# A recommendation tower on one core: two blocks cut otherwise, and another order of work in the first and the last tiles

**Profile.** One profiled execution on the slowest core, in us unless ns is written; L12 is line 12 of the kernel. 1 busy time (PEld: TensorE's weight loads), 2 busy tenths in 40 slices (PEclk: granted clock), 3 DMA queues, 4 the chain that ended last, 5 costly groups with the idle time before them and its releaser, 6 DMA issues.

```text
span 409.5 us, 12612 instructions
## 1 busy us (share of the span) xinstructions
PE 346.1 (85%) x5732; PEld 296.1 (72%) x5732; DVE 215.4 (53%) x171; ACT 130.9 (32%) x233; POOL 267.5 (65%) x288
## 2 busy tenths in 40 slices
PE   0877879999999999999999899999999924788426
PEld 0876867888888788787888688988887723577325
DVE  5898499896656466794668257753540110011001
ACT  3667431151424251423323341424152310304100
POOL 6777777777777777777777777777777777400000
PEclk9989899999999999999999999999999985989658
DMA  7966345163125312352216221441262253130030
GB/s 200 240 159 137 100 123 159 56 132 94 53 67 128 97 55 66 72 147 58 69 54 145 75 70 54 105 117 55 72 132 91 59 128 95 42 65 0 5 57 1
DMA packets 44996, 37.21 MB, mean 91 GB/s; under 512 B 33467, under 2 KB 38661, under 8 KB 44943
## 3 DMA queue, kind: packets, MB, share of 16 engines
q1 hardware_dynamic: 34308, 17.78, 19.0%
q0 software_dynamic: 8960, 18.37, 16.2%
q10 hardware_dynamic: 1675, 0.26, 0.4%
HBM read 30.19 MB, written 6.20 MB: 89 GB/s over the span
## 4 chain that ended last, share of the span: by engine, by line
PE 74%; DVE 8%; DMA 7%; issue 6%; SPq 2%; ACT 2%; ACTq 0%; DVEq 0%
PE featP L570 15%; PE featP L571 15%; PE workP L600 13%; PE workP L621 12%; PE workP L628 7%; PE featP L583 6%; DVE onehot L415 5%; PE workP L617 4%; DMA scratch<-gram 3%; DMA zT<-scratch 2%; DVE hot_lo L430 2%; PE idsP L543 2%; DMA embT<-table 1%; SPq L260 1%; SPq L269 1%
## 5 line engine op out<-in xcount | busy, mean ns | idle before, releaser
L344 POOL DMA_INDIRECT rows<-table,idx_all x280 | 266.6, 952 | 86.5 <-issue 82.3
L415 DVE TENSOR_TENSOR onehot<-idsP,rowid 125x1536 fp32r<-125x1536 f32 (+4 forms) x105 | 177.7, 1743 | 21.0 <-PE featP L571 19.8
L570 PE MATMUL featP<-onehot,hot_hi 125*128 125x512 f32 (+2 forms) x370 | 136.0, 374 | 12.6 <-DVE hot_lo L430 6.6
L571 PE MATMUL featP<-onehot,hot_lo 125*128 125x512 f32 (+2 forms) x370 | 132.2, 364 | 0.0
L570 PEld LDWEIGHTS featP<-onehot,hot_hi 125*128 125x128 f32 x370 | 71.7, 194 | 23.6 <-DVE hot_lo L430 7.1
L571 PEld LDWEIGHTS featP<-onehot,hot_lo 125*128 125x128 f32 x370 | 71.8, 194 | 7.4
L621 PE MATMUL workP<-zT,w_sb 126*128 126x256 f32 (+1 forms) x216 | 53.5, 389 | 21.8 <-DMA zT<-scratch 21.8
L600 PE MATMUL workP<-embT 128*32 128x27 f32 x4096 | 56.2, 198 | 17.9 <-issue 12.6
L600 PEld LDWEIGHTS workP<-embT 128*32 128x32 f32 x4096 | 47.1, 113 | 31.3 <-issue 29.1
L621 PEld LDWEIGHTS workP<-zT,w_sb 126*128 126x128 f32 x216 | 42.1, 214 | 28.5 <-DMA zT<-scratch 23.2
L350 DVE COPY gram<-workP 128x432 f32<-128x432 f32 x16 | 9.7, 607 | 98.1 <-PE workP L600 93.2
(11 more groups left out here) (31 smaller groups left out, 95.9 us busy)
## 6 DMA issues: line engine op xcount, KB each, us to landing
scratch<-gram SPq DMA_DIRECT2D x28, 189.0 KB
rows<-table,idx_all POOLq DMA_INDIRECT x280
zT<-scratch SPq DMA_DIRECT2D x21, 126.0 KB
embT<-table SPq DMA_DIRECT2D x3, 560.0 KB
w_sb<-table SPq DMA_DIRECT2D x2, 560.0 KB
w_sb<-w SPq DMA_DIRECT2D x1, 1024.0 KB
w_sb<-table SPq DMA_DIRECT2D x2, 448.0 KB
h1T<-table SPq DMA_DIRECT2D x2, 448.0 KB
```

The costliest lines, as they stand in the source:

```text
L344: nc.gpsimd.indirect_dma_start(rows[:, slot, m, :], None, tables[(COLD + HOT)[GROUP * g + m]], bass.IndirectOffsetOnAxis(ap=idx_all[:, k, ...
L415: nc.vector.tensor_tensor(onehot[:, j % 3, 0:hi - lo, 0:cols], idsP[0:HP, p % 2, 0:cols].unsqueeze(1).to_broadcast([HP, hi - lo, cols]), r ...
L570: nc.tensor.matmul(acc, hot_hi[n][:, c, :], columns, start=c == 0, stop=False)
L571: last = nc.tensor.matmul(acc, hot_lo[n][:, c, :], columns, start=False, stop=c == CUT[n] - 1)
```

**Timings so far.**

- time, median of 3: 415.02 us (412.59 to 415.11)
- profiled execution, its own time: 411.35 us
- its span: 409.5 us
- TensorE matmuls busy: 346.1 us, 85% of the span
- VectorE / ScalarE busy: 215.4 us, 53% / 130.9 us, 32%
- GpSimd busy: 267.5 us, 65%: 280 indirect DMAs
- mean granted TensorE clock: 0.946 of full speed

**Reference program.**

```python
import jax
import jax.numpy as jnp
...
    def _L0_rec_ref(bottom_output, embeddings):
        NUM_FEATURES = 27
        _TRIU_I, _TRIU_J = np.triu_indices(NUM_FEATURES, k=1)
        all_emb = jnp.concatenate([bottom_output[:, None, :], embeddings], axis=1)
        gram = jnp.einsum('bfd,bgd->bfg', all_emb, all_emb)
        return gram[:, _TRIU_I, _TRIU_J]
    e = jnp.stack([tbl_0[ids[:, 0]], tbl_1[ids[:, 1]], tbl_2[ids[:, 2]],
...
        tbl_25[ids[:, 25]]], axis=1)
    z = _L0_rec_ref(r_bottom_output, e)
    z = z.reshape(z.shape[0], -1)
    h = jnp.concatenate([z, r_bottom_output], axis=1)
    h = jnp.maximum(h @ W_top1 + b_top1, 0.0)
    h = jnp.maximum(h @ W_top2 + b_top2, 0.0)
    y = h @ W_top3
    return y
```

**Patch.**

- `EXTRA` of tiles 14 and 15 goes from 2 to 1: four hot tables (numbers 4 to 7 of `HOT`) are no longer gathered there, which is 8 indirect DMAs and two turns fewer. `STARTS` gives them a block of tiles 14 and 15 instead: four more picks of 256 columns (two tables of 8 row groups, two of 10).
- `LOADED` puts the tables 8, 9 and 7, whose first blocks have two tiles, ahead of 4, 5 and 6, with three; one staging place moves from `h1T` to `hotT`. Two picks of three tiles that stood in window 1 go between and behind the gram units of tile 0.
- The last two windows have a list of their own. The turns and grams of tiles 14 and 15 come first, with `hidden2` and `y` of chunk 5 and `hidden1` of chunk 6 among them; the rest of chunk 6 and all of chunks 7 and 8 come behind the last gram.
- For that, the last chunk's `zT` and bottom columns get halves of buffers of their own, and the waits follow.
- On TensorE the signal of a finished step is issued where its last matmul is; the tower becomes three functions.

```diff
 HP = 125
-EVEN_A, EVEN_B = [0, 3, 7, 11], [0, 2, 5, 9, 13]
+HOT = [9, 2, 21, 4, 22, 7, 8, 24, 12, 13]
 ODD_A, ODD_B = [2, 4, 8, 12], [2, 6, 10]
-HOT = [9, 2, 21, 4, 22, 7, 8, 24, 12, 13]
-STARTS = [ODD_A, ODD_A, ODD_B, ODD_B, EVEN_A, EVEN_A, EVEN_A, [0, 2, 6, 10], EVEN_B, EVEN_B]
+EVEN_A, EVEN_B = [0, 3, 7, 11, 14], [0, 2, 5, 9, 13]
+STARTS = [ODD_A, ODD_A, ODD_B, ODD_B, EVEN_A, EVEN_A, EVEN_A, [0, 2, 6, 10, 14], EVEN_B, EVEN_B]
...
-EXTRA = {0: 1, 1: 1, 14: 2, 15: 2}
+EXTRA = {0: 1, 1: 1, 14: 1, 15: 1}
...
-LOADED = [5, 6, 8, 4, 7, 9, 0, 1, 2, 3]
-RAW_AT = ["E0", "E1", "E2", "W2", "H1", "GR", "W2", "W1", "H1", "W1"]
+LOADED = [8, 9, 7, 4, 5, 6, 0, 1, 2, 3]
...
-LATER = sorted([b for b in blocks() if b[1] > 0], key=lambda b: b[1])
+LATER = sorted([b for b in blocks() if b[1] > 0], key=lambda b: (b[1], LOADED.index(b[0])))
...
+def part(c):
+
+    at = P if c == LAST else 0
+    return (c - 1 if c == LAST else c) % 2, slice(at, at + P * len(CHUNKS[c]))
...
-               "GR": gram[0:HP, :, :].rearrange("p j g -> p (j g)")}
+               "GR": gram[0:HP, :, :].rearrange("p j g -> p (j g)"),
+               "HT": hotT[0:HP, 0:GROUP, :].rearrange("p n b -> p (n b)")}
...
@@ -179,56 +188,65 @@
         def tower_steps(t):
 
             steps = []
-            for c, tiles in enumerate(CHUNKS):
-                if len(tiles) == 2 and t == tiles[-1] + 1:
+            for c, tiles in enumerate(CHUNKS[:LAST - 2]):
+                if t == tiles[-1] + 1:
                     steps += [("hidden1", c, 0)]
-                if len(tiles) == 2 and t == tiles[-1] + 2:
-                    steps += [("hidden1", c, 1), ("hidden2", c, 0), ("y", c, 0)]
-                if len(tiles) == 1 and t == tiles[0] + 1:
-                    steps += [("hidden1", c, 0), ("hidden1", c, 1), ("hidden2", c, 0), ("y", c, 0)]
+                if t == tiles[-1] + 2:
+                    steps += [("hidden1", c, 1)] + ([("hidden2", c, 0), ("y", c, 0)] if c < LAST - 3 else [])
             return steps
 
+        def turns(t):
+            return [("turn", t, g) for g in range(NGROUP + EXTRA.get(t, 0))]
+
+        def picks_from(t):
+            return [("pick", p, 0) for p in range(NPICK) if PICKS[p][1] == t]
+
         def window(t):
 
-            picks = [("pick", p, 0) for p in range(NPICK) if PICKS[p][1] == t + 1]
+            picks = [x for x in picks_from(t + 1) if t != 1 or x not in picks_from(2)[:2]]
+            tower = tower_steps(t)
+            late = [x for x in tower if x[0] == "y"]
+            tower = [x for x in tower if x[0] != "y"]
             steps = []
-            tower = tower_steps(t)
             if t % 2 == 0:
                 steps = picks + tower
             else:
                 while picks or tower:
                     steps += picks[:1] + tower[:1]
                     picks, tower = picks[1:], tower[1:]
-            turns = [("turn", t, g) for g in range(NGROUP + EXTRA.get(t, 0))]
-            if t >= NT - 2:
-                mixed = []
-                while turns:
-                    few = 2 if steps[1:] and steps[1][0] == "y" else 1
-                    mixed += turns[:1] + (steps[:few] if len(turns) > 1 else [])
-                    turns, steps = turns[1:], steps[few:] if len(turns) > 1 else steps
-                return mixed + steps + [("gram", t, 0), ("gram", t, 1)]
-            late = [x for x in steps if x[0] == "y"]
-            steps = [x for x in steps if x[0] != "y"]
-            middle = steps[-1:]
-            steps = steps[:-1]
+            steps, middle = steps[:-1], steps[-1:]
+            rows = turns(t)
             mixed = []
-            while len(turns) > 2:
-                mixed += turns[:1] + steps[:1]
-                turns, steps = turns[1:], steps[1:]
-            return mixed + turns + steps + [("gram", t, 0)] + middle + [("gram", t, 1)] + late
-
-        def prologue():
-
+            while len(rows) > 2:
+                mixed += rows[:1] + steps[:1]
+                rows, steps = rows[1:], steps[1:]
+            return mixed + rows + steps + [("gram", t, 0)] + middle + [("gram", t, 1)] + late
+
+        def first_window():
+
+            picks, rows = picks_from(0), turns(0)
             steps = []
-            turns = [("turn", 0, g) for g in range(NGROUP + EXTRA.get(0, 0))]
-            for p in range(len(FIRST)):
-                steps.append(("pick", p, 0))
-                if p % 2 == 1:
-                    steps += turns[:1]
-                    turns = turns[1:]
-            return steps + turns + [("gram", 0, 0), ("gram", 0, 1)]
-
-        STEPS = prologue() + [x for t in range(1, NT) for x in window(t)] + tower_steps(NT)
+            for k, x in enumerate(picks):
+                steps += [x] + (rows[k // 2:k // 2 + 1] if k % 2 == 1 else [])
+            first, second = picks_from(2)[:2]
+            return steps + rows[len(picks) // 2:] + [("gram", 0, 0), first, ("gram", 0, 1), second]
+
+        def last_windows():
+
+            c = LAST - 3
+            rows = turns(NT - 2)
+            steps = rows[:2] + [("hidden2", c, 0)] + rows[2:] + [("gram", NT - 2, 0), ("y", c, 0), ("gram", NT - 2, 1)]
+            rows = turns(NT - 1)
+            steps += rows[:3] + [("hidden1", c + 1, 0)] + rows[3:]
+            steps += [("gram", NT - 1, 0), ("hidden1", c + 1, 1), ("gram", NT - 1, 1)]
+            steps += [("hidden2", c + 1, 0), ("hidden1", c + 2, 0), ("y", c + 1, 0), ("hidden1", c + 2, 1),
+                      ("hidden2", c + 2, 0), ("y", c + 2, 0)]
+            return steps + [("hidden1", LAST, 0), ("hidden1", LAST, 1), ("hidden2", LAST, 0), ("y", LAST, 0)]
+
+        STEPS = first_window() + [x for t in range(1, NT - 2) for x in window(t)] + last_windows()
+        STAGE_AFTER = {t: max([STEPS.index(("gram", t - 1, 1))] + [STEPS.index(("pick", p, 0)) for p in range(NPICK)
+                                                                   if PICKS[p][1] <= t and t in PICKS[p][2]])
+                       for t in range(1, NT)}
         FEAT = {x: k for k, x in enumerate(x for x in STEPS if x[0] in ("pick", "turn"))}
         WORK = {x: k for k, x in enumerate(x for x in STEPS if x[0] in ("gram", "hidden1", "hidden2", "y"))}
         ON_DVE = [x for x in WORK if x[0] == "hidden2" or x[0] in ("gram", "hidden1") and x[2] == 1]
...
             for kt in parts:
                 at = (kt * KI * (NF + 1) + 1) * Q * n
                 src = scratch[c % 2, at:at + KI * (NF + 1) * Q * n].rearrange("(i s x) -> i s x", i=KI, x=Q * n)
-                eng.dma_start(zT[0:K, kt, 0:Q * n], src[:, 0:SHIFTS, :]).then_inc(z_in, 16)
+                eng.dma_start(zT[0:K, kt, part(c)[1]], src[:, 0:SHIFTS, :]).then_inc(z_in[c % 2], 16)
...
+                sp.dma_start(botT[:, c % 2, :], bottom[:, at:at + CN]).then_inc(bottom_in[c % 2], 16)
...
                 if c > 0:
-                    sp.wait_ge(work_full, WORK[("hidden1", c - 1, 1)] + 1)
+                    sp.wait_ge(work_full, WORK[("hidden1", c - 2 if shared else c - 1, 1)] + 1)
...
-                if begin > 0:
-                    act.wait_ge(emb_staged, begin)
+                if max(tiles) >= RING:
+                    act.wait_ge(emb_staged, max(tiles) - RING + 1)
...
-                act.wait_ge(feat_free, 1 + max(FEAT[("pick", p, 0)] for p in range(NPICK) if PICKS[p][1] <= t))
...
+                act.wait_ge(feat_free, 1 + max(FEAT[("pick", p, 0)] for p in range(NPICK) if t in PICKS[p][2]))
...
-                if kind == "gram" and y == 1 and x + 1 < NT:
-                    stage(x + 1)
+                for t in range(1, NT):
+                    if STEPS.index(step) == STAGE_AFTER[t]:
+                        stage(t)
                 if step == ("gram", NT - 1, 1):
-                    c = len(CHUNKS) - 1
                     for u in range(2):
                         wait_work_copied(act, ("gram", NT - 1, u))
-                    write_products(act, c, range(2, Q))
-                    act.wait_ge(work_full, WORK[("hidden1", c - 1, 1)] + 1)
-                    read_pairs(act, c, range(2, 3))
+                    write_products(act, LAST, range(2, Q))
+                    act.wait_ge(work_full, WORK[("hidden1", LAST - 2, 1)] + 1)
+                    read_pairs(act, LAST, range(2, 3))
...
-                        last.then_inc(onehot_used, 1)
-                last.then_inc(feat_full, 1)
+                        if c == CUT[n] - 1:
+                            last.then_inc(feat_full, 1)
+                        elif c == hi - 1:
+                            last.then_inc(onehot_used, 1)
+                if p + 2 < NPICK:
+                    spread_ids(p + 2)
...
-                kind, c, y = step
+                    if m == G // 2 - 1:
+                        last.then_inc(work_full, 1)
+
+            def hidden1(c, y):
+
+                step = ("hidden1", c, y)
...
-                elif kind == "hidden2":
-                    wait_work_copied(pe, ("hidden1", c, 0))
```

(104 more changed lines are left out.)

**After the run.** The kernel now needs 7.1% less time.

The changed kernel takes 385.38 us (median of 4, 383.82 to 386.62) against 415.06 us: a ratio of 0.929, 95% interval 0.9231 to 0.9348, or 29.7 us less. The profiled execution's span went from 409.5 to 382.8 us.

What follows compares the result with a forecast made beforehand. TensorE bounds the middle, the products' way through DRAM the end; -10 (first gap) - 9 (second) - 6 (short waits, clock) - 4 (start) + 7 (picks) = -22, perhaps -25 with remaining idle time: 390 us, 380 to 401.

Steps and rivals of the forecast that it cites:

- Main cause: At the end: other work fills TensorE's two waits for products through DRAM, 10 of 13 us and 9 of 10 back.
- The way to a slower end: Moved gram of tile 14 and chunk 6's hidden1 wait for the same DMA, picks cost full price: 423 us; slower 0.02.
- The clock: Near the end: short waits between the tiles' parts close, last tower and gram run at full clock: some 6 us less.
- The order alone: Last two windows: 10 and 9 us back from the two gaps, some 6 us more from short waits and clock.
- The gathers: 8 gathers fewer end GpSimd's stream some 10 us earlier, keeping it out of the way; no gain in the sum.
- The picks: Four added picks of 256 columns, 72 matmuls: 8.6 us, less two turns of 0.6 us, 7 us more in all.
- The start: Smaller first blocks let VectorE go on sooner, two picks fill the gram of tile 0: about 4 us less.
- idle time left over: At the end: the rest of the idle time perhaps takes the sum from -22 to -25 us.

**Why the prediction was right in the whole and wrong in its terms.**

The forecast was 390 us (380 to 401) and faster; measured were 385.4 us.

**Main cause: right.** The main cause of the 29.7 us is the new order of the last two windows. The forecast read the end of the kernel as bound by the way of the products through DRAM, and said that other work would be put into the two waits. With the new order of the last two tiles alone the kernel took 393.5 us against 415.6 (ratio 0.947); with everything else of the change but not the order it took 414.7 us (0.9984). TensorE's wait for the regrouped pairs went from 21.8 to 0.7 us. The transfers became no shorter (the last products took 4.04 us to DRAM before and 5.58 after). Most of their length stopped counting, since tile 14's turns and gram and the rest of chunk 5's tower lie in the first one, and the rest of chunk 6's tower and chunk 7's `hidden1` in the second. In the 13 and 10 us of the two ways through DRAM TensorE's idle time fell from 12.6 to 2.4 us and from 9.2 to 1.9 us: 10 and 7 us back, where the forecast had 10 and 9. The 1.9 us that are left in the second come of ScalarE, which waits for the last write and issues the last read before it copies a half of `hidden1` that TensorE needs. The way to a slower end that the forecast named, that the moved work would wait for the same transfers, did not come about.

**The clock: right, somewhat undersized.** The forecast gave 6 us to the full clock and to short waits. Filling the two waits of the old kernel with matmuls that no one reads, with no wait removed, gave back 9 us (0.9779, 0.9731 to 0.9828): before that the granted clock was 0.50 in the last wait of 9.85 us, in which TensorE worked 0.64 us, the lower of the two levels, 1.2 GHz, and `hidden1` behind it ran at half speed, 1.28 us for a group that otherwise takes 0.67. The page "TensorE: Matmul & The Clock Gate" of the Trainium skill, section "Part 1: The HAM clock gate", puts it that "the default state is throttled, and activity releases the throttle"; these traces agree, with 0.50 in that idle wait and 1.00 in the same stretch of the changed kernel, where TensorE worked 7.93 of 9.8 us.

**The order alone: oversized.** The forecast had 10 + 9 + 6 = 25 us for the gaps and the clock; the order alone gave 22.0. What it did not see is the next bound. Once the waits are filled TensorE reaches tile 15's turns earlier than the rows are there: in that run the last gather was issued at 353.9 us and landed 2.6 us later, and TensorE stood 4.4 us waiting for rows. The `hidden1` group behind that wait ran at half speed, 2.56 us instead of 1.30. The page "DMA: Bandwidth & Descriptors", section "Anatomy of one DMA — SWDGE (gpsimd) path", of the Trainium skill puts a fixed cost of about 2.0 us on a DMA issued from GpSimd, most of it the wait for the write's receipt; the 2.56 us here are near that.

**The gathers: wrong.** The forecast gave the 8 missing gathers no time of their own, only that they keep GpSimd "out of the way". With the new order they are worth some 6 us: the kernel with the new order, the new start and neither picks nor these gathers took 388.6 us (0.9319), that with the order alone and all gathers 393.5 (0.947). Two turns on TensorE, an estimated 1.2 us by the 0.59 us of a turn in the chain, and the new start are in these 6 us. The step that failed was to price an engine off the critical path by the old path. GpSimd issues steadily (0.94 us and 0.30 us between), all through the kernel, so 8 gathers fewer move its last one from 353.8 to 344.8 us, and that became the bound as soon as TensorE was ahead.

**The picks: wrong.** Forecast were 7 us more. The size of a matmul was right (0.12 us from one to the next in the changed kernel's chain), and the step from tile 12 to 13 is 17.8 us with the picks and 13.4 without, but nothing of that arrived at the end: without the four picks the kernel took 388.6 us (0.9319, 0.9276 to 0.9362), with them 385.4 (0.929, 0.9231 to 0.9348). Why is open. The granted clock is lower without them, 0.972 to 0.981 on average against 0.987 to 0.996, but part of that, 0.77 against 1.00 from 305 to 320 us, lies ahead of their place, and with the picks and the old order of the end it is 0.77 there as well. In that kernel the step from tile 12 to 13 is 7.8 us longer than in the kernel before, about the forecast price, and the two steps behind it, with fewer gathers and turns, are 8.1 us shorter.

**The start: wrong.** Forecast were 4 us less from smaller first blocks and from two picks in the gram of tile 0. The start alone took 416.7 us against 416.1 (1.001, 0.9975 to 1.0046). With the new order the times do not settle it (388.2 us with the old start, 0.9235 to 0.9415), but the copy of tile 12's products comes at 317.0 us with the new start and at 316.3 us with the old. That of tile 1 comes at 82.8 us in the changed kernel and came at 81.9 us before. VectorE stood 6.6 us waiting for tile 0's gram before; now it writes its one-hot columns early and stands 6.7 us waiting for TensorE to use them. A stall was moved, not closed.

In sum the forecast's error of 5 us hides larger ones. From its -25 us, the order on its own is 3 us less, the start 4 us less, and another 3 us that it put to idle time left over were not found; against that the picks cost 7 us less and the gathers bring 6 us. That makes -28; measured were -29.7, and the rest is within the intervals. Some 10 us of errors one way and 13 the other nearly cancel, so that the total came this near is in part luck.

**What to carry to other kernels.**

Where the last pieces of a pipeline wait for a round trip, ask which independent work is still left and move it there; the round trip need not get shorter, and on TensorE the gain is the wait and the half-speed work behind it. Then ask at once which engine ends next: a steady stream that was far off the path (here the gathers) can be the new end. Here TensorE did not wait for it in the old order, and in that order fewer gathers and four picks together came to nothing (0.9984). A wait that changes its object but not its length, as VectorE's did at the start, is worth nothing.

**What was not expected of the hardware.**

Added work can be free, or better than free: 42 matmuls that no one reads took 9 us off the kernel before (0.9779), and four real picks of some 4 us cost nothing that the intervals show. And the clock fell outside the two long waits as well: from 305 to 320 us it was 1.00 in the changed kernel and 0.77 without the picks, though up to tile 12 (317.0 and 319.7 us) TensorE has the same steps in both. Without the picks TensorE had worked on a gram, with no pause longer than 1.24 us, until the `hidden1` that began at 311 us ran at half speed (2.56 us for a group that takes 1.30). Why it fell in the one and not in the other is not shown.
